# Late items of an expert stage run densely, expert weights moved, and a mask applied by POOL

### What is the reference?

```python
xf = x.reshape(-1, hs); T = xf.shape[0]                 # 2048 tokens, hs = 128
capacity = int(CAPACITY_FACTOR * TOP_K * T / E)         # 512 rows for each of E = 8 experts
scores = softmax(xf @ w_router)
expert_weights, top_experts = top_k(scores, TOP_K)      # TOP_K = 2
... # a token's place at its expert counts the earlier tokens that chose it; valid = place < capacity
xb[slot] = xf[src]                                      # gathered into E x capacity rows
h = gelu(einsum('ech,ehf->ecf', xb, w1))                # w1: 128 x 512 for each expert
y = einsum('ecf,efh->ech', h, w2)                       # w2: 512 x 128 for each expert
out = zeros.at[src].add(flat_w * where(valid, y, 0))
x = layernorm(x + out + bias)
```

```python
att = where(causal, q @ k.T * scale, -inf)
y = softmax(att) @ v
```

### What does the change do?

- Items 0 to 5 are routed into slots in three pairs, as before. Items 6 and 7 are only weighed (router, places, weights), and then all 8 experts are run on all of their 256 tokens; DVE adds each expert's output times the token's weight (zero where it was not chosen or has no place).
- The expert steps, the dense steps and the final norms become chains of the list, so that they may stand between other steps; experts wait for the routing of item 5 and for the last wide attention's output.
- The weights of experts 0 to 3 are loaded into the tiles of the first layer's wide attention, which are no longer read by then; those of experts 4 to 7 go into the old place when the last wide attention is over. The expert rows, 8 buffers instead of 4, are weighed and sent back in place.
- The second pass of a causal narrow head has no mask on TensorE; after ACT's exponential POOL writes zeros above the diagonal with an affine_select on two 128x128 blocks of f32 in place, and the value matmul waits for that.
- `FIRST_PER_GAP`, the rate of heads behind the last unit, how many heads may go into one gap and the delays (`LATE`, not shown) are changed too. The final norm's scaling goes from DVE to ACT.

```diff
 LOOK, ROPE_LOOK = 2, 1
 HEADS_PER_GAP = 0.52
-FIRST_PER_GAP = 0.9
+FIRST_PER_GAP = 1.0
 FIRST_UNITS = 20
+LAST_UNITS = 138
+LAST_PER_GAP = 2.0
+LAST_LAG = 1
+M_LAG = 2
+DENSE_LAG = 2
 STORE_LAG = 2
 STACK_LAG = 3
 MAX_LAG = 6
...
+LATE = {"PE": {"out": -0.5, "av": 1.0, "xT": 0.5, "ot": 0.5, "eh": -0.5, "eo": -1}, "DVE": {"score": 0.5, "p1": 0.5, "v": 0.5, "rope": 0.0, "nm": 0.5, "ot": 1.0, "turn0": 0.5, "project": 0.5, "f": 0.5, "sum": 0.0, "sums": 0, "m": 0.5, "norm": 0.5}, "ACT": {"score": 2.5, "p2": -0.5, "x1": -0.5, "proj": 0.0, "high": -1.0, "turn1": 0.0, "mid": 0.0, "f": -0.5, "x0": -1, "av": 0.5, "m": 1.5}, "POOL": {"sums": 1.5, "mid": 1.5, "norm": 1, "f": 1, "rope": 0.5}, "SP": {"proj": 1, "nm": 1, "stack": 1.5, "context": 0.5}}
 F_STEPS = ("h", "lg", "ex", "si", "gi", "gn", "qkv", "ss", "sp", "spT", "comm", "sy", "syT", "svT", "svo", "yf")
+GROUPS = ((0, 1), (2, 3), (4, 5), (6,), (7,))
+ROUTED = 3
+EARLY = NE // 2
+WEIGHED = ("rl", "top", "struck", "chosen", "seen", "seenb", "pos", "den", "weights")
...
-    tuple(("send", k, t) for k in range(TOP) for t in range(PT))
...
+    tuple(("send", k, t) for t in range(PT) for k in range(TOP))
+
+
+def expert_steps():
+
+    steps = [("er", 0)]
+    for e in range(NE):
+        steps += [("er", e + 1)] * (e + 1 < NE) + [("eh", e, f) for f in range(FC)]
+        steps += [("eo", e - 1, c) for c in range(CC // 2)] * (e > 0)
+    return steps + [("eo", NE - 1, c) for c in range(CC // 2)]
+
+
+def dense_steps(p):
+
+    steps = []
+    for e in range(NE):
+        steps += [("dh", p, e, h) for h in range(2)] + [("do", p, e - 1)] * (e > 0)
+    return steps + [("do", p, NE - 1), ("end", p, "sum"), ("end", p, "norm")]
+
+
+ENDS = ((0, "sum"), (1, "sum"), (0, "norm"), (2, "sum"), (1, "norm"), (2, "norm"))
+EXPERT_LAG = 5
+EARLY_LAG = 6
...
@@ -243,9 +271,18 @@
               lambda b=b: since(("vals", NC * ATT.index((1, b)) + NC - 1), 1))
         chain([("x1", b, what) for what in ("yT", "y")] + norm_steps(("x1", b)),
               lambda b=b: since(("ot", NG * JOBS.index(("last", b)) + NG - 1), STEP_LAG))
-        if b % 2:
-            chain([("m", b // 2, what) for what in M_STEPS],
-                  lambda b=b: all(since(("xT", ("x1", b - n)), STEP_LAG) for n in (0, 1)))
+    for p, items in enumerate(GROUPS):
+        wanted = [what for what in M_STEPS if len(what) != 3 or what[0] != "send" or what[2] < NT * len(items)]
+        chain([("m", p, what) for what in (wanted if p < ROUTED else WEIGHED)],
+              lambda p=p, items=items: all(since(("xT", ("x1", b)), STEP_LAG) for b in items) and
+              (p == 0 or ("m", p - 1, "into" if p <= ROUTED else "weights") in done))
+    chain([("early",)], lambda: since(("out", 0, BATCH - 1), EARLY_LAG))
+    chain([("experts",)], lambda: ("out",) + ATT[-1] in done)
+    chain(expert_steps() + [("back",)] + [("end", q, what) for q, what in ENDS], lambda: ("experts",) in done and
+          since(("m", ROUTED - 1, ("send", TOP - 1, PT - 1)), EXPERT_LAG))
+    for p in range(ROUTED, len(GROUPS)):
+        chain(dense_steps(p), lambda p=p: since(("m", p, "weights"), 1) and ("experts",) in done and
+              (p == ROUTED or ("do", p - 1, NE - 1) in done))
     for n, (k, b) in enumerate(JOBS):
         src = ("a1", b) if k == "last" else ("a0", b)
 
...
-            lag = 1 if items[0][0] == "fill" else {"high": 1, "mid": 1}.get(items[0][-1], STEP_LAG)
+            lag = 1 if items[0][0] in ("fill", "er", "eh", "eo") else DENSE_LAG if items[0][0] in ("dh", "do") else \
+                LAST_LAG if unit >= LAST_UNITS else M_LAG if items[0][0] == "m" else {"high": 1, "mid": 1}.get(items[0][-1], STEP_LAG)
             if now < last + lag or (last < 0 and not ready()):
                 continue
             due.append(items.pop(0))
@@ -302,12 +340,12 @@
         due.sort(key=lambda step: 0 if step[0] == "av" else 2 if summed(step) else 1)
         for step in due:
             put(step)
-        rate = 1.0 if late else FIRST_PER_GAP if unit < FIRST_UNITS else HEADS_PER_GAP
-        credit = [min(c + rate, 1.5) for c in credit]
-        if p2 and credit[1] >= 1 and since(("nm", p2[0][0]), MAX_LAG):
+        rate = LAST_PER_GAP if unit >= LAST_UNITS else FIRST_PER_GAP if unit < FIRST_UNITS else HEADS_PER_GAP
+        credit = [min(c + rate, 2.5) for c in credit]
+        while p2 and credit[1] >= 1 and since(("nm", p2[0][0]), MAX_LAG):
             put(("p2",) + p2.pop(0))
             credit[1] -= 1
-        if p1 and credit[0] >= 1 and since(("stack", p1[0][0], p1[0][1] // HL), STACK_LAG):
+        while p1 and credit[0] >= 1 and since(("stack", p1[0][0], p1[0][1] // HL), STACK_LAG):
             put(("p1",) + p1.pop(0))
             credit[0] -= 1
...
-        w1e = part_of(hostX, P, 0, [NE, FF])
-        w2e = part_of(hostX, P, NE * FF, [NE, FC, D])
-        c_sb = [part_of(hostX, P, k * TOKENS, [BATCH * NT, D]) for k in range(TOP)]
...
+        LATER = NE - EARLY
+        dead = [t[:].rearrange("p c d -> p (c d)") if len(t.shape) == 3 else t[:] for t in (a0_wq, a0_wk, a0_wv, a0_wo)]
+        w1l = part_of(hostX, P, 0, [LATER, FF])
+        w2l = part_of(hostX, P, LATER * FF, [LATER, FC, D])
+        w1e = [t[:, 0:FF] for t in dead] + [w1l[:, e] for e in range(LATER)]
+        w2e = [t[:, FF:2 * FF].rearrange("p (c h) -> p c h", c=FC) for t in dead] + [w2l[:, e] for e in range(LATER)]
+        at = 2 * LATER * FF
+        rows = part_of(hostX, P, at, [NE, CC, ROW])
...
+        hidd = [part_of(hostS, P, TOP * ROUTED_TILES * D, [FC, SEQ]), rope[:]]
...
+                elif what == "early":
+                    sync.wait_ge(*G.filled(("y", ("a0", BATCH - 1))))
+                    for e in range(EARLY):
+                        sync.dma_start(w1e[e], dram["m_w1"][e]).then_inc(*s_we[0].inc("w"))
+                        sync.dma_start(w2e[e], dram["m_w2"][e].rearrange("(c p) h -> p c h", p=P)).then_inc(*s_we[0].inc("w"))
+                elif what == "experts":
                     sync.wait_ge(*G.filled(("y", ("a1", BATCH - 1))))
-                    for e in range(NE):
-                        sync.dma_start(w1e[:, e], dram["m_w1"][e]).then_inc(*s_we[e].inc("w"))
-                        sync.dma_start(w2e[:, e], dram["m_w2"][e].rearrange("(c p) h -> p c h", p=P))\
-                            .then_inc(*s_we[e].inc("w"))
-
...
-            for e in range(NE):
-                if e >= NROWS:
-                    sync.wait_ge(*s_back[e % NROWS].at(e - NROWS))
...
+                    sync.dma_start(w1l, dram["m_w1"][EARLY:NE].rearrange("e p f -> p e f")).then_inc(*s_we[1].inc("w"))
+                    sync.dma_start(w2l.rearrange("p e c h -> p (e c) h"),
+                                   dram["m_w2"][EARLY:NE].rearrange("e (c p) h -> p (e c) h", p=P))\
+                        .then_inc(*s_we[1].inc("w"))
+                elif what == "er":
+                    e = step[1]
+                    if e == 0:
+                        sync.wait_ge(*G.filled(("y", ("a1", BATCH - 1))))
+                        for k in range(TOP):
+                            sync.wait_ge(*s_sent[k].at(ROUTED - 1))
+                    sync.dma_start(rows[:, e], slots_d[e * CAPACITY:(e + 1) * CAPACITY]
+                                   .rearrange("(c p) w -> p c w", p=P)).then_inc(*s_rows[e].inc(e))
+                elif what == "back":
+                    sync.wait_ge(*s_back.at("rows"))
+                    sync.wait_ge(*G.filled(("p2", len(JOBS) - 2, NH - 1)))
+                    for q in range(ROUTED):
+                        ts = tiles_of(q)
+                        for k in range(TOP):
+                            sync.dma_start(c_sb[k][:, ts], sums_d[k * TOKENS + ts.start * P:k * TOKENS + ts.stop * P]
+                                           .rearrange("(t p) d -> p t d", p=P)).then_inc(*s_part[q].inc("c"))
...
+            def cut(n, h):
+
+                slot = (NH * n + h) % NPX
+                pool.wait_ge(*G.emptied(("p2", n, h)))
+                here = px[:, slot, 0:2 * SEQ].rearrange("p (a b) -> p a b", a=2)[:, :, 0:P]
+                g.affine_select(out=here, in_=here, compare_op=ALU.is_ge, fill=0.0, base=0, pattern=[[0, 2], [1, P]],
+                                channel_multiplier=-1).then_inc(*s_po.inc(("cut", n, h)))
...
+            def send_back(e, half):
+
+                pool.wait_ge(*G.emptied(("ye", e, half)))
+                for c in range(CC // 2 * half, CC // 2 * half + CC // 2):
+                    g.indirect_dma_start(sums_d, bass.IndirectOffsetOnAxis(
+                        ap=rows[:, e, c, D + 1:D + 2].bitcast(U32), axis=0),
+                        rows[:, e, c, 0:D], None, bounds_check=TOP * TOKENS - 1, oob_is_err=False)\
+                        .then_inc(*s_back.inc("rows"))
...
+                    a.activation(hidd[n % 2][:, 2 * h:2 * h + 2], G.bank(key).rearrange("p (f n) -> p f n", f=2),
+                                 ACT.Gelu_apprx_tanh).then_inc(*G.empties(key))
```

(145 more changed lines are left out.)

264 lines of the change are left out of this document (112 added, 152 removed).

### What does the profiler show before the change?

How to read it: one execution, slowest core, us unless ns; L and a number is a source line. 1 busy time by engine, 2 the same in 40 slices (tenths; PEclk the granted TensorE clock), 3 DMA queues, 4 the chain that set the end, 5 groups by cost and what they waited for, 6 DMA issues and landing times.

```text
span 1339.7 us, 28492 instructions
## 1 busy us (share of the span) xinstructions
PE 1145.6 (86%) x9850; PEld 839.9 (63%) x9850; DVE 858.1 (64%) x2481; ACT 734.5 (55%) x2210; POOL 567.5 (42%) x636
## 2 busy tenths in 40 slices
PE   6789999899998989999998899998999987762870
PEld 4567677576776666766776666766666665431650
DVE  4457567577677867775775777787778786442004
ACT  3545656466575665666656556665665664432320
POOL 4332332354334632463225456555546554123352
PEclk9999999699999999998999999999999999665995
DMA  9321201221112211221002222222212222301113
GB/s 254 96 79 28 80 20 32 58 78 53 33 59 55 69 41 33 77 61 60 20 2 86 53 56 72 70 55 66 77 47 74 51 81 88 103 11 47 37 49 97
DMA packets 75757, 84.05 MB, mean 63 GB/s; under 512 B 13589, under 2 KB 56772, under 8 KB 75616
## 3 DMA queue, kind: packets, MB, share of 16 engines
q1 hardware_dynamic: 71216, 73.90, 19.4%
q0 software_dynamic: 3104, 7.97, 2.0%
q10 hardware_dynamic: 1296, 0.36, 0.1%
HBM read 46.37 MB, written 18.94 MB: 49 GB/s over the span
## 4 chain that ended last, share of the span: by engine, by line
PE 57%; DVE 14%; ACT 10%; issue 9%; POOL 5%; DMA 3%; SPq 1%; POOLq 0%; ACTq 0%; DVEq 0%
PE banks L1442 7%; PE banks L1492 7%; ACT hostX L901 7%; PE banks L1593 5%; PE banks L1472 4%; PE banks L1426 4%; PE banks L1506 4%; PE banks L1469 4%; PE banks L1579 3%; PE banks L1552 2%; PE banks L1623 2%; PE banks L1481 2%; DVE nm L1158 2%; PE banks L1785 2%; PE banks L1452 2%
## 5 line engine op out<-in xcount | busy, mean ns | idle before, releaser
L780 POOL TENSOR_TENSOR hostX<-hostX,rsum 128x256 f32<-128x256 f32 (+1 forms) x256 | 206.7, 829 | 317.0 <-DVE rsum L1075 315.1
L989 ACT ACTIVATE hostP<-banks 128x512 f32<-128x512 f32 (+1 forms) x384 | 217.0, 572 | 105.1 <-PE banks L1579 70.6
L901 ACT ACTIVATE hostX<-banks,nmax 128x128 f32<-128x128 f32 (+1 forms) x512 | 208.2, 429 | 0.0
L1158 DVE TENSOR_REDUCE nm<-banks 128x2 f32<-128x512 f32 x256 | 173.5, 682 | 47.3 <-PE banks L1552 46.0
L1481 PE MATMUL banks<-ident,hostX 128*128 128x128 f32 x768 | 118.9, 275 | 5.5 <-DVE nm L1158 4.5
L1593 PE MATMUL banks<-hostP,va 128*32 128x256 f32 (+1 forms) x1536 | 105.3, 395 | 15.6 <-ACT hostP L989 14.5
L1492 PE MATMUL banks<-hostX 128*64 128x256 f32 (+1 forms) x1024 | 116.1, 349 | 2.3 <-DVE hostX L1082 1.8
L1579 PE MATMUL banks<-hostS 75*128 75x256 bf16 x512 | 104.0, 293 | 8.7 <-DMA hostS<-nmp 5.0
L901 ACT ACTIVATION_READ_ACCUMULATOR hostX<-banks,nmax 128x1 f32 x512 | 110.7, 216 | 0.0
L1426 PE MATMUL banks<-mask,identb 128*128 128x128 bf16 x768 | 86.1, 225 | 27.0 <-ACT hostX L901 25.9
L1492 PEld LDWEIGHTS banks<-hostX 128*64 128x64 f32 x1024 | 64.5, 140 | 66.9 <-issue 49.2
(11 more groups left out here) (290 smaller groups left out, 2529.8 us busy)
## 6 DMA issues: line engine op xcount, KB each, us to landing
hostX<-hostX SPq DMA_DIRECT2D x256, 64.0 KB, 2.0
hostS<-parts_d SPq DMA_DIRECT2D x48, 288.0 KB
hostS<-parts_d SPq DMA_DIRECT2D x144, 96.0 KB
parts_d<-part SPq DMA_DIRECT2D x48, 192.0 KB, 2.3
hostX<-in_m_w SPq DMA_DIRECT2D x16, 256.0 KB, 6.1
slots_d<-hostP POOLq DMA_DIRECT2D x1, 2080.0 KB, 15.6
hostS<-slots_d SPq DMA_DIRECT2D x8, 260.0 KB, 2.8
sums_d<-hostP POOLq DMA_DIRECT2D x1, 2048.0 KB, 14.6
```

The lines of the kernel that those rows point to most:

```text
L780: ins = g.tensor_tensor(out=here, in0=here, op=ALU.mult, in1=rsum[:, p % 2, t].unsqueeze(2).to_broadcast([P, 2, hi - lo]))
L901: ins = a.activation(probs[:, p % NPR, r, lo:hi], xs[:, r, lo:hi], ACT.Exp, bias=nmax[:, p % 2, t, r:r + 1], accum_out=sums[:, p % 2, t, r ...
L989: a.activation(px[:, m % NPX, 0:width], G.bank(key)[:, 0:width], ACT.Exp)\
L1158: ins = v.tensor_reduce(nm[:, n % 2, :, h], s.rearrange("p (t n) -> p t n", t=2), AX.X, ALU.max, negate=True)
```

### How long did it take before?

| | before |
|---|---|
| median of 3 runs | 1339.24 us (1336.19 to 1339.37) |
| profiled execution | 1341.51 us, span 1339.7 us |
| busy share of PE, DVE, ACT, POOL | 86%, 64%, 55%, 42% |
| mean granted TensorE clock | 0.929 of full |

### Faster or slower?

New time over old: 1.0107, so slower.

The changed kernel takes 1352.36 us (median of 4 runs, 1348.12 to 1354.91), against 1338.97 us before; the ratio is 1.0107, with a 95% interval of 1.0064 to 1.0150. It is slower by about 13 us where 37 us less were forecast.

A forecast was written before the change was run, and what follows sets the result against it. TensorE bounds the kernel up to about 1100 us, behind that chains of waits. Experts from 1178 plus 112 give 1290; 10 for the last norm and 8 for turns and waits give 1308, less 6 filled: 1302 us, range 1276 to 1328.

The forecast's parts named there:

- The mask matmuls are worth 22 us of TensorE: Dense stretch: removing 256 turned mask matmuls, 35.5 us of TensorE, counts 22 us, so the attention ends near 1181 us.
- POOL is busy only 42% and should hide 128 selects: Narrow causal heads: POOL gets 128 selects, but is busy only 42% of the span and should hide them.
- The tail gets some 15 us shorter, as routed experts start before item 7 is done: Tail: routed experts no longer wait for item 7 and start near 1178 us, filling the routing time of the last pair.
- 18 us for turns, waits and the last norm together: End of the kernel: 10 us for the last normalise with sum and statistics, 8 for turning rows and waits among chains.
- 6 for filled gaps: From 1150 to 1200 us: of 13 us that TensorE idles, at a clock of 0.66, 6 us are taken as filled.
- Scatter, reload and norms of six items run under the dense work: Tail: these steps for the six routed items run while TensorE does the experts of the two dense items.
- The dense items cost another 56 us of TensorE: Tail: two dense items pass 4096 rows through the experts, as many as the slots hold, adding 56 us.
- The way to the other side: Value matmuls wait for POOL's selects, masks bring nothing, experts begin only at 1224 us: 1352 us; chance of slower 0.08.

### Why was the prediction wrong?

The main cause is POOL's select. Zeroing above the diagonal on POOL costs 1.6%, 19 us between the medians: the changed kernel takes 1352.4 us, with selects and mask matmuls both left out it takes 1333.5, and with the masks back on TensorE 1332.6 (ratios to before 1.0107, 0.9945 and 0.9963). The kernel before with this part of the change alone takes 1352.5 us, as slow as all of the change.

- *The mask matmuls are worth 22 us of TensorE.* This step failed, first in its size: the row said 35.5 us busy, but that time holds the overlapping ends of pipelined matmuls. In the order of time the matmul behind a pair of masks starts 0.12 us after it, so that 128 pairs take 15 us. The Trainium skill's page "Perfetto Trace Analysis", section "Identifying the Most-Contended Engine", says that matmul busy share is not a good measure of how close TensorE is to its roofline, because pipelined instructions look smaller in the trace. Here busy time misled the other way, as measured: a pair of masks is shown as 0.28 us and takes 0.12. And even the 15 us were not there to be had: with neither masks nor selects the kernel took 1333.5 us against 1332.6 with the masks. In single profiles the kernel without them was 5.9 us ahead at 691 us and 2.7 behind at 916, after a stretch in which it was granted less of the clock (0.92 against 0.98 from 750 to 850 us). TensorE's busy share of nine tenths was read as "TensorE sets the pace", but it waits in between for the other engines; work taken from it did not move the end.
- *POOL is busy only 42% and should hide 128 selects.* This step failed most. The work is small, 0.43 us each, 54 us in all. But a select comes between ACT's exponential and the value matmul, and in a queue served in order. Placed early, POOL stood 132 us at them (and 104 us less than before at its wait for DVE's row sums), with rotary products and powers of the norms behind; placed one and a half gaps later, POOL stood 63 us, TensorE's value matmuls stood 21.9 us instead of 3.7, and the kernel took 1354.9 us. POOL's wait alone, with the masks on TensorE and no select, cost 8 us (1340.6 against 1332.6); with the selects as well it was 13.5 us (1346.1), and the difference of these two lies inside the intervals. So beside the mask matmuls the wait is most of the price. How the 19 us of the kernel without them divide between the wait, the selects' work, the value matmuls' delay and a lower clock (0.86 of full from 750 to 850 us, against 0.98 with the masks back and no selects) is not settled: with the selects placed later the clock was 0.98 there too, and the kernel no faster. Selects on a tile of their own, waiting for nobody, weren't tried.
- *The tail gets some 15 us shorter, as routed experts start before item 7 is done.* Overlap came, gain did not: from the last value matmul of the wide attention to the end it was 214.9 us before and is 214.3. The dense matmuls began 68 us behind that mark and the routed ones 80 (the forecast's sum has 75 for the experts). TensorE then worked 127 us up to 1339 instead of 112, since turning rows and the last job's own attention lie among the expert steps and the clock was below full in two stretches (0.92 for 30 us, 0.78 for 14), and it stood 12 us in that time, of which 8 in one piece; 7 us for the last norm came behind. The sum allowed 18 us for turns, waits and the last norm together and took off 6 for filled gaps: this term was the one too small, 12 us where the trace shows 34 (15 of work beyond the 112, 12 standing, 7 for the norm).
- *Scatter, reload and norms of six items run under the dense work.* They did, but they also stopped it: ACT waited 11.7 us at the first routed norm, first for rows from DRAM and then for DVE's sums and statistics of two pairs, with item 7's Gelu behind it, and TensorE stood from 1317 to 1325 us; the 16 matmuls after it took 3.76 us instead of 1.95. With these norms put further back TensorE was busy through that stretch, and the kernel took 1343.8 us (ratio 1.0048 against 1.0107, with intervals that just meet). ACT also loads tables nine times in the tail instead of once, since Gelu and the last exponentials alternate. "ScalarE: Activation LUTs" of the Trainium skill, section "What ACT_TABLE_LOAD costs", gives about 1283 ns for a load, and the trace shows 1283; no run here tells what these loads cost the end.
- *The dense items cost another 56 us of TensorE.* This held: at the full clock the 8 hidden matmuls of a dense expert take 1.73 us and the 16 of its output 1.78 (for a routed one 3.44 and 3.57), and two dense items have sixteen of each.
- *The way to the other side.* The forecast named value matmuls that wait for POOL's selects, and experts that begin only at 1224 us, at 1352 us together. The culprit was named rightly, but that the time came out was luck: in the trace the value matmuls stood only 3.7 us for selects, and the first dense matmul started at 1200.

All of the change but the selects gains 5 us (ratio 0.9963), where the forecast had 15 for it. By the profiles these do not come from the tail, which takes 215.6 us in that kernel against 214.9 before, but from the long stretch, whose last value matmul starts at 1115.7 us instead of 1124.8.

### What carries over to other kernels?

A busy share of 42% alone does not say whether an engine can take one more link in a chain: ask what the new instruction waits for, what stands behind it in the same queue, and who waits for its result. Before counting what a removed matmul is worth, take the distance to the next one's start and look whether the engine waits nearby; a nine-tenths busy TensorE may still have room. When two streams share in-order queues, look in each queue for work of the one that stands behind a wait of the other: here moving the norms that wait for DRAM further back took 8.6 us off the median, with intervals that just meet.

### What was not expected of the hardware?

Leaving out 256 mask matmuls altogether made no measurable difference (0.9945 against 0.9963). Beside the selects, the kernel with the extra matmuls was, if anything, the faster one (1.0043 against 1.0107), and from 750 to 850 us it was granted 0.88 of the clock against 0.86: the time was not smaller where TensorE had less to do.

Nor does a wait of TensorE alone tell what clock it is granted behind it. After the same wait of 2.7 us for DVE the 32 matmuls of an attention's output projection took 5.62 us in the changed kernel, whose clock was 0.60 of full in those 10 us, and 3.84 us with the masks back on TensorE and no selects, at the full clock.
